# Graph layer on one core: column tiles staged at once, 74-row transfers split into 64 and 10, pads first, product one k by k

## The chip, the core and the metric

The kernel runs on one core of a Trainium2 chip. The metric is device time in microseconds (us) of one launch. The kernel before took 318.5 us (median of 3 runs, 312.01 to 319.82).

## What is computed

There are 1354 nodes with 512 features (`x`), a 0/1 adjacency `adj` with ones on its diagonal, and 10,000 index pairs. Cut to what matters, with the layer's inner names kept:

```python
# _L0_gnn_ref: attention over the pairs that are edges
q = (x[sub] @ Wq.T + bq).reshape(-1, 8, 64);  k = (x[obj] @ Wk.T + bk).reshape(-1, 8, 64)
att = ((q * k).sum(-1) / 8).T
scores = zeros((8, n, n)).at[:, sub, obj].set(att)
scores = where(adj == 0, -inf, scores);  diagonal = 1e-07
x1 = layernorm(x + softmax(scores, axis=2).sum(0) / 8 @ x)
# _L1_gnn_ref: Coefficient2 and A are both adj
B = (adj + adj.T) / 2 + eye;  dinv = B.sum(1) ** -0.5
out = layernorm(x1 + adj @ (dinv[:, None] * B * dinv[None, :]) @ x1)
```

## The kernel before

**Tiles and products.** The nodes are cut into C = 11 tiles of 128 rows, the last of which (TAIL) has 74. Three dense products run on PE, each as 11 output chunks i and 11 steps k, with float32 data cut into two float16 terms (`terms[:, 0]`, the high one, and `terms[:, 1]`, the low one). A chunk so costs 22 matmuls of 128x512, each with a weight load of its own.
- Product one multiplies the transposed adjacency (`at`, float16) by `x`. Chunks 0 to 5 (GROUP_A) go k by k (`together_step`, L587), so step k has 12 matmuls. Chunks 6 to 10 (GROUP_B) then go one after the other in hardware loops (`in_turn`, L598), 110 matmuls.
- Product two multiplies `bm` (adj plus its transpose plus 2 on the diagonal) by the normalised rows. Chunks 0 to 4 (AHEAD) go k by k, ten matmuls a step. Chunks 5 to 10 (BESIDE) go one by one at places put in by hand between the small matmuls of the sparse part (`bx_chunks`).
- The last product multiplies `at` by product two's result, again 132 matmuls k by k and 110 in turn.

**Sparse part.** Most scores are zero, so only the pairs that are edges need the attention. DVE turns the pairs into flat indices (L766 to L775), and POOL gathers one adjacency value for each of the 10,000 pairs by 79 indirect DMAs (`kept`, L408). DVE ranks the pairs that are kept (L890 to L895), with two one-column matmuls on PE between (L641, L642; called "the ranks" below). PE packs them by one-hot matmuls (L653, "the pack"), POOL gathers their rows of `x` (L423), PE makes q and k (L667 to L673), and a long chain of small DVE operations with small matmuls follows. It ends in a change of product two's result (`change_product`, L708), which the last product takes up. There is one tile of such pairs in this data.

**Staging.** SP issues nearly all DMAs, in program order. The 11 column tiles (`adj_t`, 128 x 1354 float32, 677 KB) pass through three slots of `stage` (L344), then the 11 row tiles (`adj`) through the same three (L359); each issue waits until the tile three before it has been cast to float16. ACT casts the even column tiles (L481), DVE the odd ones (L800). ACT casts the row tiles but 1, 3 and 5, which are DVE's (L834), and the casts sum the rows too. DVE then adds `at` to the row tile (L837) and the diagonal (L838). The diagonal of `adj` is loaded by two element-wise DMAs (L345, L346).

**Start.** DVE makes eleven pads by memsets (L743 to L753). SP waits for six of them and loads `x` in three pieces and the 74-row tile. DVE finds the largest |x| (L782, L786), PE transposes it (L612), DVE makes the scale of it on one partition, PE spreads it (L615), DVE copies it (L794). Then ACT makes the high terms and DVE the low ones (L803).

**The dense rows.** In three parts (PARTS: tiles 0 to 5, 6 to 8, 9 and 10) DVE combines product one with `x` (L857), takes statistics (L861), ACT takes roots (L504), DVE inverts (L813), ACT normalises (L510) and makes the high terms of product two (L516), DVE the low ones (L825). The terms of product two are written over those of product one. ACT's order is: row casts 0, 2, 4; product one's chunks 0 to 5 out of PSUM (L486, "evacuations"); row casts 6, 7, 8, chunk 6, casts 9 and 10, chunk 7; then the parts. DVE's order ends: part three, then the wait for the gather (`kept_in`) and the ranks. On PE the ranks stand after six of product two's eleven steps, the pack after nine.

## Time and profile before

| | us |
|---|---|
| median of 3 runs | 318.5 |
| lowest and highest | 312.01, 319.82 |
| the profiled execution, its own time | 310.63 |
| span of its profile, first to last instruction | 309.1 |
| PE busy / weight loads / DVE / ACT / POOL | 204.9 / 87.0 / 143.2 / 81.8 / 92.2 |

The profiled execution took 1.5 us more than its span and 7.9 us less than the median of the runs. Busy shares are averages over stages with quite different limits, so the page is only where the reading begins. "issue" names idle time of an engine for which the profile shows no wait. PEld is PE's weight load, which normally lies beside the matmul before it. PEclk is TensorE's granted clock: 1.00 is 2.4 GHz and 0.50 is 1.2 GHz.

### The profile page before, as it was taken

The numbers are of one execution on the slowest core, as the hardware profiler recorded it, in microseconds if no ns is written. First come the engines' busy times: TensorE is split into PE (matmuls) and PEld (weight loads), VectorE is DVE, ScalarE is ACT, GpSimd is POOL, SyncE is SP. The second block draws the span as 40 slices with busy tenths as digits, with TensorE's granted clock in tenths as the row PEclk, the third lists the DMA queues.
The fourth block names the chain that finished last, engine by engine and source line by source line (L and its number), as shares of the span: only waits on it lengthen the run. The fifth ranks groups of instructions, "written<-read, shape, count | busy, mean of one in ns | idle before, by whom it ended". The sixth has DMA issues, their size and how long they took to land.

```text
span 309.1 us, 2891 instructions
## 1 busy us (share of the span) xinstructions
PE 204.9 (66%) x874; PEld 87.0 (28%) x874; DVE 143.2 (46%) x351; ACT 81.8 (26%) x130; POOL 92.2 (30%) x107
## 2 busy tenths in 40 slices
PE   0019723222122229999949999999698799999980
PEld 0003300000000003444314474443244244444430
DVE  7557560780000000394599650028595653559431
ACT  1025631310000000472894102130401321216312
POOL 2777777777777710000000002006210100000000
PEclk9999955555555557999979977999989999999997
DMA  5937844982000000030898202004401460004211
GB/s 191 340 109 232 296 134 148 319 293 71 0 0 0 0 0 2 0 107 35 276 330 312 73 6 68 0 0 140 178 34 34 158 233 5 2 0 171 86 50 54
DMA packets 16623, 34.69 MB, mean 112 GB/s; under 512 B 5148, under 2 KB 5274, under 8 KB 16610
## 3 DMA queue, kind: packets, MB, share of 16 engines
q1 hardware_dynamic: 13074, 30.74, 29.1%
q0 software_dynamic: 3536, 3.79, 4.2%
q8 instruction: 6, 0.10, 0.1%
q14 instruction: 7, 0.06, 0.1%
HBM read 25.66 MB, written 8.86 MB: 112 GB/s over the span
## 4 chain that ended last, share of the span: by engine, by line
PE 49%; issue 28%; DVE 8%; ACT 7%; DMA 5%; DVEq 0%; POOLq 0%
PE ps L587 32%; PE ps L598 9%; DMA stage<-in_adj 3%; PE ps L673 2%; PE ps L653 2%; ACT u L486 2%; ACT xs L510 1%; PE ps L708 1%; ACT bm L493 1%; DMA work<-v_rows 1%; DMA v_rows<-work 1%; PE ps L670 1%; PE ps L683 1%; DVE stats L861 1%; ACT xs L576 1%
## 5 line engine op out<-in xcount | busy, mean ns | idle before, releaser
L587 PE MATMUL ps<-terms,at 128*128 128x512 f16 x264 | 74.8, 421 | 64.8 <-issue 61.0
L408 POOL DMA_INDIRECT kept<-in_adj_t,at_idx x79 | 78.4, 992 | 28.5 <-issue 23.8
L587 PEld LDWEIGHTS ps<-terms,at 128*128 128x128 f16 x264 | 26.6, 102 | 111.3 <-issue 83.2
L598 PE MATMUL ps<-terms,at 128*128 128x512 f16 x220 | 47.8, 379 | 0.0
L857 DVE SCALAR_TENSOR_TENSOR xs<-xs,ratio,u 128x512 f32<-128x512 f32 x11 | 7.6, 748 | 60.9 <-ACT u L486 60.8
L598 PE MATMUL ps<-terms,bm 128*128 128x512 f16 x132 | 31.0, 394 | 0.0
L587 PE MATMUL ps<-terms,bm 128*128 128x512 f16 x110 | 27.6, 416 | 4.7 <-DVE terms L825 4.7
L598 PEld LDWEIGHTS ps<-terms,at 128*128 x220 | 21.5, 98 | 26.0
L486 ACT ACTIVATE u<-ps,scale 128x512 f32<-128x512 f32 x11 | 6.8, 688 | 63.8 <-PE ps L587 63.8
L419 POOL CAST so_i<-slots 128x2 int32 x2 | 0.4, 190 | 75.6 <-DVE slots L926 75.6
L598 PEld LDWEIGHTS ps<-terms,bm 128*128 128x128 f16 x132 | 13.3, 101 | 17.6 <-issue 4.0
L587 PEld LDWEIGHTS ps<-terms,bm 128*128 128x128 f16 x110 | 11.4, 105 | 20.0 <-issue 9.8
L837 DVE TENSOR_TENSOR bm<-bm,at 128x1408 f16<-128x1408 f16 x11 | 9.8, 889 | 13.9 <-issue 9.5
L493 ACT ACTIVATE bm<-stage 128x1354 f16<-128x1354 f32 (+1 forms) x8 | 10.6, 1343 | 15.4 <-DMA stage<-in_adj 12.6
L540 ACT ACTIVATE u<-ps 128x512 f32<-128x512 f32 x11 | 6.0, 600 | 32.6 <-PE ps L587 17.9
L1106 DVE TENSOR_TENSOR u<-u,ps 128x512 f32<-128x512 f32 x11 | 7.5, 687 | 14.5 <-PE ps L708 14.5
L571 ACT ACTIVATE terms<-u,dinv_z 128x512 f16<-128x512 f32 x11 | 7.8, 721 | 21.1 <-DVE u L1106 21.1
L1121 DVE SCALAR_TENSOR_TENSOR xs<-ps,xs 128x512 f32<-128x512 f32 x11 | 7.4, 674 | 12.4 <-PE ps L598 8.9
L612 PE MATMUL ps<-ident,peak 128*1 128x128 f32 x1 | 0.4, 371 | 19.2 <-issue 19.2
L576 ACT ACTIVATE xs<-xs,nmr,rstd 128x512 f32<-128x512 f32 x11 | 8.9, 813 | 15.3 <-DVE nmr L1117 15.3
L475 ACT ACTIVATE terms<-xs,scale 128x512 f16<-128x512 f32 x11 | 7.3, 707 | 19.2 <-issue 19.2
L481 ACT ACTIVATE at<-stage 128x1354 f16<-128x1354 f32 (+1 forms) x6 | 8.0, 1327 | 15.3 <-DMA stage<-in_adj_t 14.4
(223 smaller groups left out, 208.8 us busy)
## 6 DMA issues: line engine op xcount, KB each, us to landing
stage<-in_adj_t SPq DMA_DIRECT2D x10, 677.0 KB
stage<-in_adj SPq DMA_DIRECT2D x10, 677.0 KB
u_rows<-u SPq DMA_DIRECT2D x10, 257.5 KB
x_rows<-xs SPq DMA_DIRECT2D x10, 256.0 KB
xs<-x_rows SPq DMA_DIRECT2D x10, 256.0 KB
out<-xs SPq DMA_DIRECT2D x10, 256.0 KB
xs<-in_x SPq DMA_DIRECT2D x2, 768.0 KB, 4.6
kept<-in_adj_t,at_idx POOLq DMA_INDIRECT x79
```

What stands on the lines that cost most here:

```text
L408: pool.indirect_dma_start(out=kept[:, c:c + 1], out_offset=None, in_=adj_flat, in_offset=bass.IndirectOffsetOnAxis(ap=at_idx[:, c:c + 1], ...
L481: act.activation(at[0:rows, k, 0:N], stg[0:rows, k % STAGES, 0:N], ACT.Copy, accum_out=col_a[0:rows, k:k + 1]).then_inc(at_even, 1)
L486: act.activation(u[:, i, 0:H], ps[:, bank, :], ACT.Copy, scale=scale[:, 1:2]).then_inc(ax_out, 1)
L493: act.activation(bm[0:rows, r, 0:N], stg[0:rows, n % STAGES, 0:N], ACT.Copy, accum_out=row_a[0:rows, r:r + 1]).then_inc(rows_s, 1)
L571: act.activation(terms[:, 0, i, :], u[:, i, 0:H], ACT.Copy, scale=dinv_z[:, i:i + 1]).then_inc(zt_hi, 1)
L576: act.activation(xs[:, i, :], xs[:, i, :], ACT.Identity, scale=rstd[:, i:i + 1], bias=nmr[:, i:i + 1]).then_inc(scaled, 1)
L587: m = pe.matmul(ps[:, i, :], matrix[:, k, i * P:(i + 1) * P], terms[:, s, k, :], start=first and s == 0, stop=last and s == 1)
L598: m = pe.matmul(ps[:, bass.ds(bank_of(i), 1), :].rearrange("p o d -> p (o d)"), matrix[:, k, bass.ts(i, P)], terms[:, s, k, :], start=(k = ...
L837: main(dve.tensor_tensor(bm[:, r, :], bm[:, r, :], at[:, r, :], ALU.add))
L857: dve.scalar_tensor_tensor(xs[:, i, :], xs[:, i, :], ratio[:, i:i + 1], u[:, i, 0:H], ALU.mult, ALU.add).then_inc(v_step, 1)
L1106: dve.tensor_tensor(u[:, i, 0:H], u[:, i, 0:H], ps[:, 6 + i % 2, :], ALU.add).then_inc(last_added, 1)
L1121: dve.scalar_tensor_tensor(xs[:, i, :], ps[:, i % 8, :], 1.0 / ZS, xs[:, i, :], ALU.mult, ALU.add).then_inc(y_added, 1)
```

## The change

- **Column tiles.** All 11 column tiles are issued at once, without waits, into homes of their own: four in `u`, five in `bm`, two in `stage`. The row tiles go to `stage` and `work`, and only an issue that reuses a home waits. The loads and casts see a tile's row as two halves of 677.
- **74-row transfers** (of `x`, `adj_t`, `adj`, `u`, `x1`, the output) go as one of 64 and one of 10 rows.
- **Pads.** SP waits for two pads only. DVE makes five pads and `ones`, then the indices in four operations instead of ten (they are clamped to the matrix instead of set to zero where a pair isn't used), and the other pads after. The diagonal is taken from `at` on DVE (`own_entries`), and the two element-wise DMAs go. `slot_cols` is copied by ACT instead of DVE.
- **Scale.** PE's transpose gives the maximum to all partitions, so the spreading matmul goes. `x` comes in pieces of 4, 3, 2 and 2 tiles.
- **Product one.** Both chunk groups go k by k, with no loop. GROUP_B's chunks 8, 9 and 10 take banks 3, 4 and 5. After each of its steps PE signals `ax_read`, and ACT may write over that step's terms.
- **Dense rows in two parts** (0 to 5, 6 to 10). ACT normalises a tile and makes its high term at once (`norm_and_high`): tiles 0, 1, 2, then the evacuations of chunks 6 to 10, then tiles 3, 4, 5, later 6 to 10. Row tiles 3 and 7 are DVE's. The diagonal is added to bm for several tiles at once.
- **Product two.** All eleven steps and three of the six other chunks stand ahead of the ranks on PE, one before the pack, one before q and k, and one in the last sparse loop, now ahead of that loop's small matmul.

ACT, from the row casts to product two's last high term, before:

```order
L493 ACTIVATE bm,row_a<-stage 128x1354 x3
L486 ACTIVATE u<-ps,scale 128x512 x6
...
L504 ACT_TABLE_LOAD
L504 ACTIVATE roots<-squares 128x2x6
L510 ACTIVATE xs<-xs,nmr,inverse 128x512 x6
L486 ACTIVATE u<-ps,scale 128x512 x3
L516 ACTIVATE terms<-xs,dinv_x 128x512 x6
L504 ACTIVATE roots<-squares 128x2x3
```

The same place of the changed kernel (L521 is the evacuation, L542 the normalisation, L549 the high term):

```order
L521 ACTIVATE u<-ps,scale 128x512 x6
...
L538 ACTIVATE roots<-squares 128x2x6
L542 ACTIVATE xs<-xs,nmr,inverse 128x512
L549 ACTIVATE terms<-xs,dinv_x 128x512
...
L521 ACTIVATE u<-ps,scale 128x512 x5
L542 ACTIVATE xs<-xs,nmr,inverse 128x512
L549 ACTIVATE terms<-xs,dinv_x 128x512
...
L538 ACTIVATE roots<-squares 128x2x5
```

The high terms of tiles 0 to 2 stood behind the evacuations of chunks 8 to 10 and now stand ahead of those of 6 to 10.

PE, from the end of product one to the pack (bm marks product two), before:

```order
L587 MATMUL ps<-terms,bm 128x512 x60
L641 MATMUL ps<-total16,above16 128x1
L642 MATMUL ps<-total16,ones16 128x1
L587 MATMUL ps<-terms,bm 128x512 x30
...
L653 MATMUL ps<-code,work 128x3 x16
```

PE at the same place of the changed kernel, with product one ahead of it:

```order
L645 MATMUL ps<-ident,peak 128x128
L619 MATMUL ps<-terms,at 128x512 x242
L619 MATMUL ps<-terms,bm 128x512 x110
L631 MATMUL ps<-terms,bm 128x512 x66
L682 MATMUL ps<-total,above 128x1
L683 MATMUL ps<-total,ones 128x1
L631 MATMUL ps<-terms,bm 128x512 x22
...
L692 MATMUL ps<-code,work 128x3 x16
```

The ranks (L641, now L682) had 60 matmuls of product two ahead of them and now have 176. The diff, cut to its core:

```diff
-X_LOADS = [(0, 3), (3, 7), (7, C)]
+X_LOADS = [(0, 4), (4, 7), (7, 9), (9, C)]
-PARTS = [(0, 6), (6, 9), (9, C)]
+PARTS = [(0, 6), (6, C)]
+TAIL_ROWS = [(0, 64), (64, TAIL)]
-STEPS_TO_RANKS, STEPS_TO_PACK = 6, 9
-BEFORE_QK, AFTER_QK, IN_LOOP2, IN_LOOP3, IN_LOOP4 = 1, 1, 1, 1, 1
-ROWS_V = (1, 3, 5)
+BEFORE_RANKS, BEFORE_PACK, BEFORE_QK, IN_LOOP4 = 3, 1, 1, 1
+ROWS_V = (3, 7)
+STAGE_T = [("u", 0), ("u", 1), ("u", 2), ("u", 3), ("bm", 0), ("bm", 1), ("bm", 2), ("bm", 3), ("bm", 4), ("stage", 0), ("stage", 1)]
+STAGE_R = [("stage", 2), ("work", 0), ("work", 1), ("work", 2), ("stage", 0), ("stage", 1), ("stage", 2), ("work", 0), ("work", 1), ("work", 2), ("stage", 0)]
...
-            return i if i < 8 else i - 3
+            return i if i < 8 else i - 5
...
-            sp.wait_ge(pads, 6)
+            sp.wait_ge(pads, 2)
...
             for k in range(C):
-                if k >= STAGES:
-                    j = k - STAGES
-                    sp.wait_ge(at_odd if j % 2 else at_even, j // 2 + 1)
-                rows = P if k < C - 1 else TAIL
-                sp.dma_start(stg[0:rows, k % STAGES, 0:N], adj_t[k * P:k * P + rows, :]).then_inc(stage_in[k % STAGES], 16)
-            sp.dma_start(a_ii[:, 0:C - 1].rearrange("p (c o) -> p c o", o=1), bass.AP(tensor=adj_t.tensor, offset=0, ap=[[N + 1, P], [P * (N + 1), C - 1], [1, 1]])).then_inc(aii_in, 16)
-            sp.dma_start(a_ii[0:TAIL, C - 1:C],
-                         bass.AP(tensor=adj_t.tensor, offset=(C - 1) * P * (N + 1), ap=[[N + 1, TAIL], [1, 1]])).then_inc(aii_in, 16)
+                for a, b in node_rows(k):
+                    sp.dma_start(staged(STAGE_T[k])[a:b, :, :], halves(adj_t[k * P + a:k * P + b, :])).then_inc(col_in[k], 16)
+            for r in range(C):
+                before = [q for q in range(r) if STAGE_R[q] == STAGE_R[r]]
+                if before:
+                    rows_cast(sp, before[-1])
+                elif STAGE_R[r] in STAGE_T:
+                    k = STAGE_T.index(STAGE_R[r])
+                    sp.wait_ge(at_odd if k % 2 else at_even, k // 2 + 1)
+                for a, b in node_rows(r):
+                    sp.dma_start(staged(STAGE_R[r])[a:b, :, :], halves(adj[r * P + a:r * P + b, :])).then_inc(row_in[r], 16)
...
-            for r in (0, 2, 4):
+            for r in ROWS_S[:6]:
                 adj_rows(r)
             for i in GROUP_A:
                 ax_evacuate(i, i)
+            for r in ROWS_S[6:]:
+                adj_rows(r)
             roots_of(0)
-            dense_norm(0)
-            ax_evacuate(8, ax_bank(8))
-            ax_evacuate(9, ax_bank(9))
-            ax_evacuate(10, ax_bank(10))
-            high_terms(0)
+            act.wait_ge(nmr_ready, 1)
+            for i in (0, 1, 2):
+                norm_and_high(i)
+            for i in GROUP_B:
+                ax_evacuate(i, ax_bank(i))
+            for i in (3, 4, 5):
+                norm_and_high(i)
...
-            pe.matmul(ps[:, 7, P:P + 2], ones[0:1, :], peak_i[0:1, 2:4].bitcast(f32), start=True, stop=True).then_inc(scale_row, 1)
...
-            in_turn(6, 8, lambda i: None, lambda i: i, at, ax_done)
-
-            in_turn(8, C, lambda i: pe.wait_ge(ax_out, i - 2), lambda i: i - 3, at, ax_done)
-            pe.wait_ge(ax_out, 5)
+            def bank_left(i):
+
+                if i >= 8:
+                    pe.wait_ge(ax_out, ax_bank(i) + 1)
+
+            for k in range(C):
+                m = together_step(k, k == 0, k == C - 1, bank_left, lambda k: None, at, ax_done, GROUP_B, ax_bank)
+                if k < C - 1:
+                    m.then_inc(ax_read, 1)
...
-            for k in range(0, STEPS_TO_RANKS):
-                pe.wait_ge(bm_ready, k + 1)
+            for k in range(C):
+                if k in (0, 6):
+                    pe.wait_ge(bm_ready, 1 if k == 0 else 3)
                 bx_step(k)
+            bx_chunks(0, BEFORE_RANKS)
 
             pe.wait_ge(base_in, 1)
...
-            two_way(0, 6)
+            for lo, hi in ((0, 6), (6, C - 1), (C - 1, C)):
+                own_entries(lo, hi)
+            two_way(0, 7)
+            add_identity(0, 6)
             dense_rows(0)
-            two_way(6, C)
             dense_finish(0)
+            two_way(7, C)
+            add_identity(6, C - 1)
+            add_identity(C - 1, C)
+            low_terms(0, 6)
             dense_rows(1)
-            low_terms(0, 2)
             dense_finish(1)
-            low_terms(2, 4)
-            dense_rows(2)
-            low_terms(4, 7)
-            dense_finish(2)
-            low_terms(7, C)
+            low_terms(6, C)
```

## Rows read from the trace of the kernel before

**Rows 1.** The chain of waits by total; engine, line waited for, us, times, longest.

```profile
PE ps L587 <- issue: 61.0, 31, 2.9
```

**Rows 2.** Windows: stretch, PE, PEld, DVE, ACT, POOL busy; PEclk, DMA share, GB/s.

```profile
30.00:35.00 5.00, 5.00 (x25) 2.29 (x24) 1.88 (x2) 2.65 (x4) 3.78 (x5) 1.00 0.82 286
75.00:80.00 5.00, 1.17 (x2) 0.21 (x2) 0.00 (x0) 0.00 (x0) 3.78 (x5) 0.50 0.02 0
```

**Rows 3.** Timeline of PE: start, us, line, count, idle before and releaser.

```profile
23.62 12.75 PE L587 MATMUL ps<-terms,at 128*128 128x512 f16 x48 [2.32 <-ACT at L481]
38.51 0.58 PE L587 MATMUL ps<-terms,at 128*128 128x512 f16 x1 [2.14 <-issue]
112.15 0.59 PE L587 MATMUL ps<-terms,at 128*128 128x512 f16 x1 [2.21 <-issue]
114.95 15.15 PE L587 MATMUL ps<-terms,at 128*128 128x512 f16 x54 [2.21 <-issue]
129.94 23.91 PE L598 MATMUL ps<-terms,at 128*128 128x512 f16 x110
```

**Rows 4.** Timeline of ACT and DVE at product one's step k = 4.

```profile
29.21 1.41 DVE L803 SCALAR_TENSOR_TENSOR terms<-xs,scale,terms 128x512 f16<-128x512 f32 x2
31.97 1.33 ACT L481 ACTIVATE at<-stage 128x1354 f16<-128x1354 f32 x1 [4.64 <-DMA stage<-in_adj_t]
```

**Rows 5.** Timeline of POOL: the first and the last of the 79 gathers.

```profile
7.86 1.22 POOL L408 DMA_INDIRECT kept<-in_adj_t,at_idx  x1 [4.76 <-DVE at_idx L775]
109.06 0.94 POOL L408 DMA_INDIRECT kept<-in_adj_t,at_idx  x1 [0.30 <-issue]
```

**Rows 6.** Timeline of DVE at the start: the last maximum, the scale.

```profile
16.59 2.29 DVE L782 TENSOR_REDUCE peak<-xs 128x1 f32<-128x2048 f32 x1 [4.24 <-DMA xs<-in_x]
21.34 0.16 DVE L794 COPY scale<-ps 128x2 f32<-128x2 f32 x1 [0.74 <-PE ps L615]
```

**Rows 7.** Timeline of PE from product two to the change of its result.

```profile
158.51 14.46 PE L587 MATMUL ps<-terms,bm 128*128 128x512 f16 x60 [4.66 <-DVE terms L825]
172.93 0.18 PE L641 MATMUL ps<-total,above 128*128 128x1 f16 x1
179.51 5.00 PE L653 MATMUL ps<-code,work 128*128 128x3 f16 x79
195.49 1.04 PE L667 MATMUL ps<-ident,gath 128*128 128x128 f32 x8
205.73 4.91 PE L598 MATMUL ps<-terms,bm 128*128 128x512 f16 x22
241.30 1.04 PE L708 MATMUL ps<-dz,stage 128*128 128x512 f16 x4 [0.82 <-DVEq L1097]
```

**Rows 8.** Groups by line: busy us, mean ns of one, idle before.

```profile
L486 ACT ACTIVATE u<-ps,scale 128x512 f32<-128x512 f32 x11 | 6.8, 688 | 63.8 <-PE ps L587 63.8
L510 ACT ACTIVATE xs<-xs,nmr,inverse 128x512 f32<-128x512 f32 x11 | 8.1, 802 | 3.9 <-DVEq L820 3.9
L516 ACT ACTIVATE terms<-xs,dinv_x 128x512 f16<-128x512 f32 x11 | 7.1, 713 | 0.1
L857 DVE SCALAR_TENSOR_TENSOR xs<-xs,ratio,u 128x512 f32<-128x512 f32 x11 | 7.6, 748 | 60.9 <-ACT u L486 60.8
L861 DVE BATCH_NORM_STATS2 stats<-xs 128x6 f32<-128x512 f32 x11 | 6.8, 681 | 0.1
```

**Rows 9.** Chain that ended last: the wait for row tile 10, which has 74 rows.

```profile
134.21 10.75 DMA stage<-in_adj
```

**Rows 10.** Waits of SP's queue, and a full 128-row transfer's us to landing.

```profile
SPq L68 <- DMA out<-xs: 5.0, 1, 5.0
v_rows<-work POOLq DMA_DIRECT2D x1, 256.0 KB, 2.4
```

**Rows 11.** Timeline of POOL: the second gather of the kept pairs' rows.

```profile
187.85 0.95 POOL L423 DMA_INDIRECT gath<-in_x,so_i  x1 [0.30 <-issue]
gath<-in_x,so_i POOLq DMA_INDIRECT x4, 3.7
```

More of the change, by code:

```diff
@@ L102, in build, with staged, node_rows, halves @@
         row_x0 = words[:, 18 * P + 4 * H:18 * P + 5 * H]
-        stg = stage[:, :].rearrange("p (s n) -> p s n", s=STAGES)
+        homes = {
+            "stage": stage[:, :],
+            "work": work[:, :].bitcast(f32),
+            "u": u[:, :, :].rearrange("p c d -> p (c d)"),
+        }
+        def staged(place):
+            home, slot = place
+            if home == "bm":
+                return bm[:, 2 * slot:2 * slot + 2, 0:N].bitcast(f32)
+            step = NP if home == "stage" else N
+            return homes[home][:, slot * step:slot * step + N].rearrange("p (w n) -> p w n", w=2)
+        def node_rows(i):
+            return [(0, P)] if i < C - 1 else TAIL_ROWS
+        def halves(row):
+            return row.rearrange("p (w n) -> p w n", w=2)
+        def landed(i):
+            return 16 * len(node_rows(i))
+        def columns_in(eng, k):
+            eng.wait_ge(col_in[k], landed(k))
+        def rows_in(eng, r):
+            eng.wait_ge(row_in[r], landed(r))
         w_sb = stage[:, 0:2 * HC * H].rearrange("p (w c n) -> p w c n", w=2, c=HC)
@@ L488, in adj_rows @@
             def adj_rows(r):
-                n = C + r
                 rows = P if r < C - 1 else TAIL
-                act.wait_ge(stage_in[n % STAGES], 16 * (n // STAGES + 1))
-                act.activation(bm[0:rows, r, 0:N], stg[0:rows, n % STAGES, 0:N], ACT.Copy,
+                rows_in(act, r)
+                if r == 0:
+                    act.wait_ge(at_odd, 5)
+                if r == C - 1:
+                    act.wait_ge(pads, 8)
+                act.activation(halves(bm[0:rows, r, 0:N]), staged(STAGE_R[r])[0:rows, :, :], ACT.Copy,
                                accum_out=row_a[0:rows, r:r + 1]).then_inc(rows_s, 1)
-            for r in (0, 2, 4):
-                adj_rows(r)
-            for i in GROUP_A:
-                ax_evacuate(i, i)
             def roots_of(m):
@@ L553, in _ @@
                 act.activation(k_sb, ps[:, 6, :], ACT.Copy).then_inc(l1_k_sb, 1)
-            for i in AHEAD[1:]:
+            for i in range(early, C - IN_LOOP4):
                 bx_evacuate(i)
@@ L566, in _ @@
                 with act.If(t < 1):
-                    for i in BESIDE[-IN_LOOP4:]:
+                    for i in range(C - IN_LOOP4, C):
                         bx_evacuate(i)
@@ L579, in _, with together_step @@
         def _(pe):
-            def together_step(k, first, last, bank_free, ready, matrix, done, chunks=GROUP_A):
+            def together_step(k, first, last, bank_free, ready, matrix, done, chunks=GROUP_A, bank_of=lambda i: i):
                 ready(k)
@@ L656, in _ @@
             pe.wait_ge(bias_in, 32)
-            for k in range(STEPS_TO_PACK, C):
-                bx_step(k)
             pe.wait_ge(l1_slots, tiles)
-            bx_chunks(0, BEFORE_QK)
+            bx_chunks(BEFORE_RANKS + BEFORE_PACK, BEFORE_QK)
             with pe.Fori(0, tiles) as t:
@@ L771, in _, with pieces @@
+            def pieces(n):
+                (lo, hi), arrived = X_LOADS[n], x_in[n]
+                dve.wait_ge(arrived, 16 if hi < C else 16 + landed(C - 1))
+                dve.tensor_reduce(peak[:, 1 + n:2 + n], xs[:, lo:hi, :].rearrange("p c d -> p (c d)"), AX.X, ALU.max,
+                                  apply_absolute_value=True).then_inc(v_step, 1)
+                main.n += 1
+            pieces(0)
             main(dve.tensor_tensor(ok[:, :], pg[:, :, 0], pg[:, :, 1], ALU.mult))
             main(dve.tensor_tensor(ok2[:, :], pf[:, :, 0], pf[:, :, 1], ALU.not_equal))
+            for n in range(1, len(X_LOADS)):
+                pieces(n)
@@ new lines, in _ @@
+            dve.sem_inc(scale_ready, 1)
+            main(dve.tensor_scalar(terms[:, 0, 0, :], xs[:, 0, :], scale[:, 0:1], None, ALU.mult))
+            for k in range(C):
+                if k:
+                    dve.wait_ge(x_hi, k)
+                dve.scalar_tensor_tensor(terms[:, 1, k, :], xs[:, k, :], scale[:, 0:1], terms[:, 0, k, :],
+                                         ALU.mult, ALU.subtract).then_inc(x_lo, 1)
+                if k == 0:
+                    main(dve.tensor_scalar(scale[:, 1:2].bitcast(i32), peak_i[:, 1:2], float((254 - TOP) * (1 << 23)), None, ALU.add))
+                if (k + 1) % 2 and k + 1 < C:
+                    columns_in(dve, k + 1)
+                    dve.tensor_scalar(halves(at[:, k + 1, 0:N]), staged(STAGE_T[k + 1]), 1.0, 0.0, ALU.mult, ALU.add,
+                                      accum_out=col_a[:, k + 1:k + 2]).then_inc(at_odd, 1)
```

232 lines of the change are left out of this document (107 added, 125 removed).

## The prediction

> **What bounds the kernel now.** I read the waits first: PE idles 61.0 us in 31 pieces with no releaser, only "issue" [rows 1]. The windows show where: at 30 to 35 us PE is wholly busy at 2.4 GHz, at 75 to 80 us it does two matmuls in 5 us at 1.2 GHz, while DVE and ACT do nothing, DMA is at 0.02 and only POOL gathers [rows 2]. PE's timeline gives the outline [rows 3]: the first 48 matmuls of product one, steps k = 0 to 3, take 12.75 us; then come 30 single matmuls from 38.51 to 112.15, mostly 2.80 us apart (2.21 idle and 0.59 busy); from 114.95 the rest of group A runs together, and group B's 110 take 23.91, 0.217 us each. Product one ends at 129.94 + 23.91 = 153.85, 130.2 us after it began; at 0.217 its 242 matmuls would want 53. So about 75 us of the span are this **drip**, and everything dense behind it waits. Its data were there: the low terms of k = 3 and 4 are done at 30.6 and the cast of column tile 4 at 33.3 [rows 4], over 3 us before PE stopped at 36.37 (23.62 + 12.75).
>
> Behind product one the ranks come at 172.93, the pack at 179.51, q and k from 195.49 to 205.73, the change of product two at 241.30 [rows 7], and the last product and output fill the remaining 67.8 us. The gathers last from 7.86 to 110.0 [rows 5]; they are long done at the ranks.
>
> **The cause of the drip** decides the forecast, and no row names it. It isn't the gathers alone: PE ran its 48 matmuls at full pace beside them. The clock follows, since 1.2 GHz costs 0.43 us a matmul, not 2.80. What the rows do show is that the drip begins exactly at a step's border, the first at which PE had used up what it had been given: its instructions for step 4 are held by waits on the low terms and on column tile 4, freed only 3 us before, since that tile had to wait for a staging slot. I take this as its condition: PE must catch up with its own instruction stream while the gathers run. In the changed kernel it doesn't catch up (below).
>
> **The parts, from the profiled execution's span of 309.1.**
>
> *Start and product one.* The index part is moved ahead of two big pads and cut from ten operations to four, so the gathers start some 2.4 us earlier: six operations and their gaps at about 0.28, 1.7, and 0.7 of pads. They take 102 us, so they land near 109.5. The last piece of x has landed when its maximum starts at 16.59 and takes 2.29; the scale is there at 21.50 [rows 6]. Now the 74-row tile doesn't trail, the last piece has 2 tiles instead of 4 (half of 2.29), and the spreading matmul with its copy, 0.9 us, goes; the first terms no longer wait on ACT. I put PE's start at 16.9 instead of 23.62: bounds 14 and 22. Tiles then arrive without slots, one in about 2.1 us (677 KB at some 330 GB/s, the 286 GB/s of a stretch with idle slots being the low end [rows 2]); a step wants 12 x 0.217 = 2.6 us. PE so never catches up with its tiles. The sum for product one is 4.7 us for the first 11 matmuls at 1.2 GHz, 231 x 0.2175 = 50.2, and 1.5 for banks 3 to 5, which wait until ACT is through its casts of row tiles: 56.4, end at **73.3 instead of 153.85, -80.6**. The row casts and the part sums have up to 110 us of idle DVE and ACT before, and now about 25 us before group A ends; 11 row tiles come in 23 us, each 1.3 us of ACT or 1.6 of DVE, so they fit with little to spare: up to 5 us more.
>
> *Product one to the ranks.* Before: 4.66 idle, then 60 matmuls in 14.46 [rows 7], 19.1 in all. After: the terms of tiles 0 to 2 are ready when product one ends, so the 4.66 go. Steps 0 to 5 take 60 x 0.217 = 13.0, to 86.3. ACT meanwhile has five evacuations and tiles 3 to 5: 5 x 0.69 + 3 x (0.80 + 0.71) from 71.5 [rows 8], so DVE's low term 5 is done about 80.5. Only behind it in DVE's order stands part two: small operations 1.2, 5 x 0.75, 5 x 0.68, 1.3, root and inverses 1.3, then ACT's 1.51 and a low term 0.75: step 6 can start at 92.9. PE idles 6.5 us and falls to 1.2 GHz; steps 6 to 10 take 8 x 0.427 + 42 x 0.217 = 12.5, to 105.4. Three chunks, 66 x 0.217 = 14.4, end at 119.8, and only then do the ranks run. That is 46.5, **+27.4**. The gathers' landing at 109.5 is 10 us inside of it; this costs something only if product one keeps its drip, when they have long landed.
>
> *Ranks to the change.* The pack ends at 184.51, 11.6 after the ranks [rows 7], behind steps that now stand elsewhere. The five one-hots of DVE that feed it end about 9 us after the ranks and bound it: -1.4. Before, PE had a step and a half and a chunk between pack and q, k: 11.0 us. Now it has one chunk (4.8) and then waits for the gathered rows, which before landed at 187.85 + 3.7 = 191.6, 7.1 after the pack's end [rows 11]: -3.9. From q and k to the change is 45.8 us [rows 7], a chain of small operations; the chunks that lay in it go, but none held it. PE idles in it now and its small matmuls run at 1.2 GHz: some 12 of about 0.3 us become twice as long, +3 (0 to 6; the one chunk left may hold the last small matmul by 2).
>
> *End.* SP's last wait is 5.0 us for the 74-row store; a full 128-row transfer of 256 KB landed in 2.4 [rows 10]: -2.6 (0 to -3.6). The same shows for row tile 10, whose 74 rows ACT waited 10.75 us for [rows 9]. The Trainium skill's page "DMA: Bandwidth & Descriptors" (section "Why a DMA increments its semaphore by 16 and not by 1") says that the engines used are the largest number up to 16 that divides the rows: 2 for 74, 16 for 64, 10 for 10. By that rule the two stores take under the 2.4 us of a full tile plus one more issue, so the sum would be the same within 0.5.
>
> Sum: -80.6 + 27.4 - 1.4 - 3.9 + 3.0 - 2.6 = -58.1; span 251.0, and with the 1.5 us around it **252.5 us**. If the drip has varied between runs (the median is 7.9 above the profiled execution), it leaves no such difference once gone.
>
> **Rivals.**
> 1. *The drip stays (slower).* Place: PE's product one. For it: the gathers, their number and their pace are untouched; PE's instructions are the same up to there; and nothing in the change is aimed at PE's issue. It decides if what starts the drip is the count of instructions or the gathers' length and not the catching up. PE would come out near 112, group B end near 150.5 (-3.4 instead of -80.6), and the 176 matmuls now ahead of the ranks are pure delay, since the gathers have landed: -3.4 + 27.4 - 1.4 - 3.9 + 3.0 - 2.6 = +19.1, 328.2 and 1.5: **330 us**. The Trainium skill's page "Runtime: NRT & Kernel Launch" (section "Instruction fetch mechanics") says that straight code is streamed ahead and only taken branches outside of the window stall it. By that rule straight product one should not drip; the trace disagrees, with 30 single matmuls in straight code. It therefore gives no help that unrolling group B ends it, and speaks for this rival.
> 2. *A shorter drip.* It starts when PE meets its first late tile or bank, at about 49 us, and lasts until the gathers end near 108. Group B instead of A drips: some 80 of 110 matmuls are left at 110, product one ends at 128 instead of 73, and the rest follows as in rival 1: 309.1 + (128 - 153.85) + 22.5 = 305.8, **307 us**. Anything from 265 to 320 belongs here.
> 3. *The start isn't as quick.* Without a drip, column tiles at 250 GB/s come every 2.7 us, casts of rows push group B by 5 more and the sparse chain keeps 6 us of the slow clock: 252.5 + 8 + 3 = **264 us**. I keep it inside the forecast's own range, 244 to 265.
>
> **How the numbers follow.** Forecast with its own range 0.57, rival 1 0.31, rival 2 0.12. About 2% is what a measurement of this kernel can tell from no change. Rival 2 lies two thirds faster by over that, a third within it or slower; so faster 0.57 + 0.07 = 0.64, same 0.04, slower 0.32. The range reaches from 244 to rival 1 and the 7.9 us by which the median exceeds the profiled execution, cut to 336.
>
> **What would show it.** Right: no single matmuls 2.8 us apart in product one, PE at 2.4 GHz from 22 to about 86 us, product one over near 73, a wait of 5 to 8 us before step 6, the ranks near 120, q and k near 137, the last store's wait near 2.5. Wrong: the same "issue" idle beside the gathers (rival 1 if the ranks stand near 197, rival 2 if between), or a gather that ends after 120 and holds the ranks. If the drip goes and the time isn't near 252, the terms behind product one are mis-sized.

## The result: slower, and the profile after

The changed kernel takes 331.22 us (median of 10 runs, 327.7 to 332.95) where the kernel before takes 315.26 (10 runs, 312.01 to 319.89): a ratio of 1.0547, interval 1.0492 to 1.0603. Here and below a ratio leaves out runs over 1.5% above the fastest of the same kernel, so it isn't the quotient of the medians. The profiled execution took 327.63 us with a span of 326.1, against 310.63 and 309.1. The forecast was 252.5, and rival 1, "the drip stays", said 330.

The page of the changed kernel, its span in 40 slices of 8.2 us, tenths busy, and the granted clock under it:

```profile
PE   0087325431122399999939999894517399999992
POOL 5777787777777100000000000202601100000000
PEclk9999655555555559999969999699556779999997
DMA  6999994000000000097143000200711072001412
```

PE starts early and is mostly idle from slice 5 to slice 14, where POOL's gathers end; the loads are done at slice 7. The wait that led the reading before is there again, of the same size as [rows 1]:

```profile
PE ps L619 <- issue: 60.9, 39, 2.5
```

The same windows as [rows 2]. At 30 to 35 us PE, wholly busy before, is now at 1.39 of 5 us: the drip has come earlier. DMA's busy share is 1.03 instead of 0.82, though it moves 247 GB/s in these 5 us and 286 before.

```profile
30.00:35.00 5.00, 1.39 (x5) 0.29 (x3) 3.47 (x5) 2.65 (x4) 4.05 (x4) 1.00 1.03 247
75.00:80.00 5.00, 1.17 (x2) 0.21 (x2) 0.00 (x0) 0.00 (x0) 3.77 (x4) 0.50 0.02 0
```

PE's timeline (start, us, line, count, idle before and its releaser), to be laid beside [rows 3] and [rows 7]:

```profile
17.59 12.41 PE L619 MATMUL ps<-terms,at 128*128 128x512 f16 x47 [2.48 <-issue]
31.21 0.38 PE L619 MATMUL ps<-terms,at 128*128 128x512 f16 x1 [1.21 <-issue]
...
109.16 0.59 PE L619 MATMUL ps<-terms,at 128*128 128x512 f16 x1 [2.21 <-issue]
111.95 2.71 PE L619 MATMUL ps<-terms,at 128*128 128x512 f16 x4 [2.21 <-issue]
115.45 34.76 PE L619 MATMUL ps<-terms,at 128*128 128x512 f16 x148 [0.79 <-issue]
150.06 13.11 PE L619 MATMUL ps<-terms,bm 128*128 128x512 f16 x60
168.87 12.52 PE L619 MATMUL ps<-terms,bm 128*128 128x512 f16 x50 [5.70 <-DVE terms L855]
181.22 14.41 PE L631 MATMUL ps<-terms,bm 128*128 128x512 f16 x66
195.47 0.17 PE L682 MATMUL ps<-total,above 128*128 128x1 f16 x1
...
212.68 1.04 PE L704 MATMUL ps<-ident,gath 128*128 128x128 f32 x8
...
260.44 2.92 PE L735 MATMUL ps<-dz,stage 128*128 128x512 f16 x6 [5.57 <-DVEq L1151]
```

PE does 47 matmuls without a break, 48 before; then come singles and pieces of 2 or 4, with singles 2.80 us apart in the end, until 4.7 us after POOL's last gather; then the rest of product one runs at full pace. The first and last gather, to be compared with [rows 5], lie 3.1 and 2.7 us earlier:

```profile
4.73 1.16 POOL L438 DMA_INDIRECT kept<-in_adj_t,at_idx  x1 [1.63 <-DVE at_idx L780]
106.33 0.94 POOL L438 DMA_INDIRECT kept<-in_adj_t,at_idx  x1 [0.30 <-issue]
```

The wait for the last store, 5.0 us in [rows 10], is 1.4:

```profile
SPq L71 <- DMA out<-xs: 1.4, 1, 1.4
```

### The profile page after: what moved, and what is told of

The parts are those of the page before. It is cut to its first block, busy times and chain, and to the rows that moved or that the text cites. A ratio compares the mean times of both kernels' runs of the same rounds, so it can differ in the third digit from the quotient of the medians.

```text
span 326.1 us, 2803 instructions
## 1 busy us (share of the span) xinstructions
PE 213.7 (66%) x872; PEld 88.6 (27%) x872; DVE 139.4 (43%) x329; ACT 85.9 (26%) x132; POOL 92.6 (28%) x107
## 4 chain that ended last, share of the span: by engine, by line
PE 61%; issue 21%; DVE 12%; ACT 3%; DMA 2%; DVEq 1%; ACTq 0%
PE ps L619 35%; PE ps L631 17%; PE ps L710 2%; DVE peak L804 2%; PE ps L735 2%; DMA xs<-in_x 2%; PE ps L692 1%; PE ps L719 1%; DVE xs L906 1%; DVE stats L910 1%; ACT u L521 1%; ACT xs L542 1%; ACT terms L549 1%; PE ps L707 1%; ACT xs L608 0%
## 5 line engine op out<-in xcount | busy, mean ns | idle before, releaser
L619 PE MATMUL ps<-terms,at 128*128 128x512 f16 x374 | 103.7, 419 | 62.1 <-issue 60.9
L619 PEld LDWEIGHTS ps<-terms,at 128*128 128x128 f16 x374 | 37.9, 102 | 126.7 <-issue 90.3
L906 DVE SCALAR_TENSOR_TENSOR xs<-xs,ratio,u 128x512 f32<-128x512 f32 x11 | 7.5, 748 | 73.3 <-ACT u L521 73.3
L521 ACT ACTIVATE u<-ps,scale 128x512 f32<-128x512 f32 x11 | 6.6, 695 | 84.0 <-PE ps L619 84.0
L631 PE MATMUL ps<-terms,at 128*128 128x512 f16 x110 | 23.9, 379 | 0.0
L855 DVE SCALAR_TENSOR_TENSOR terms<-xs,dinv_x,terms 128x512 f16<-128x512 f32 x11 | 8.1, 750 | 16.8 <-ACT terms L549 16.8
L631 PEld LDWEIGHTS ps<-terms,at 128*128 x110 | 10.7, 98 | 13.0
L1175 DVE SCALAR_TENSOR_TENSOR xs<-ps,xs 128x512 f32<-128x512 f32 x11 | 7.4, 673 | 12.4 <-PE ps L631 8.9
L735 PE MATMUL ps<-dz,stage 128*128 128x512 f16 x22 | 7.7, 445 | 5.6 <-DVEq L1151 5.6
L826 DVE SCALAR_TENSOR_TENSOR terms<-xs,scale,terms 128x512 f16<-128x512 f32 x11 | 8.2, 750 | 5.6 <-issue 3.7
L542 ACT ACTIVATE xs<-xs,nmr,inverse 128x512 f32<-128x512 f32 x11 | 8.9, 806 | 1.5 <-DVEq L850 1.5
```

Source lines behind the costliest of these rows:

```text
L521: act.activation(u[:, i, 0:H], ps[:, bank, :], ACT.Copy, scale=scale[:, 1:2]).then_inc(ax_out, 1)
L542: act.activation(xs[:, i, :], xs[:, i, :], ACT.Identity, scale=inverse[:, 0, i:i + 1], bias=nmr[:, i:i + 1]).then_inc(x1_ready, 1)
L619: m = pe.matmul(ps[:, bank_of(i), :], matrix[:, k, i * P:(i + 1) * P], terms[:, s, k, :], start=first and s == 0, stop=last and s == 1)
L631: m = pe.matmul(ps[:, bass.ds(bank_of(i), 1), :].rearrange("p o d -> p (o d)"), matrix[:, k, bass.ts(i, P)], terms[:, s, k, :], start=(k = ...
L735: m = pe.matmul(ps[:, 6 + c % 2, :], bm_e[:, c * P:(c + 1) * P], dz[:, s, :], start=(s == 0), stop=(s == 1))
L826: dve.scalar_tensor_tensor(terms[:, 1, k, :], xs[:, k, :], scale[:, 0:1], terms[:, 0, k, :], ALU.mult, ALU.subtract).then_inc(x_lo, 1)
```

## The experiments

**First question: what does the drip hang on?** Theory A: on the gathers, whatever PE does. Theory S: PE is given a fixed stock of instructions at the program's start. Theory I: only new straight code comes slowly beside the gathers. Theory J: the gathers slow every PE instruction, looped or not. Four kernels, all made from the one before.

*e1_no_gather*:

```diff
-            for c in range(EC):
+            for c in range(0):
                 pool.indirect_dma_start(out=kept...
```

> The kernel before without its 79 gathers; the gathered values are set to zero by a memset, so no pair is kept and the sparse part works on an empty tile (still one tile, all instructions run). Theory A (the drip is tied to the gathers): no single matmuls 2.8 us apart, product one ends near 80 us instead of 154, time near 310.6 - 75 = 236 us. Theory B (the drip is tied to the place in PE's instruction stream, whatever POOL does): product one still ends at 150 or later, time within 3 us of 310. Theory C (it needs PE to catch up with late tiles, as the prediction held) doesn't tell this run from A.

Measured: 246.29 us, span 244.8. PE's timeline has no single; but chunks 8 to 10 wait for ACT, which is behind its row casts (the last wait is 6.24), so product one ends at 89.7 rather than near 80, and the time is 10 us above what was expected with theory A. Theory B, whose time was near 310, falls.

```profile
23.59 31.17 PE L587 MATMUL ps<-terms,at 128*128 128x512 f16 x132 [2.33 <-ACT at L481]
54.60 9.66 PE L598 MATMUL ps<-terms,at 128*128 128x512 f16 x44
82.95 6.75 PE L598 MATMUL ps<-terms,at 128*128 128x512 f16 x22 [6.24 <-ACT u L486]
```

*e2_half_gather*: the loop is `range(40)`.

> The kernel before with 40 of its 79 gathers; the other columns of the gathered values are set to zero, so about half of the kept pairs are missed. The gathers end near 7.9 + 40 x 1.29 = 59.5 us instead of 110. Theory A: the drip ends about 5 us after them, near 64 us instead of 115, product one near 116 us, time near 310.6 - 42 = 269 us (the drip makes a little progress per us). Theory B: unchanged, near 310 us.

Measured: 268.24 us. The last of the 40 gathers ends at 60.3 and PE is at full rate from 63.87, as its timeline shows. The drip starts as before and ends with the gathers, 3.6 us behind the last. Product one ends at 106.6 rather than near 116, and what lies behind it takes 160.1 us instead of 155.2, so the time fits the expectation better than its terms do.

```profile
23.38 13.18 PE L587 MATMUL ps<-terms,at 128*128 128x512 f16 x48 [2.32 <-ACT at L481]
...
61.77 0.59 PE L587 MATMUL ps<-terms,at 128*128 128x512 f16 x1 [2.22 <-issue]
63.87 19.02 PE L587 MATMUL ps<-terms,at 128*128 128x512 f16 x74 [1.51 <-issue]
```

*e3_dummies*:

```diff
             pe.wait_ge(consts, 6)
+            for n in range(60):
+                pe.matmul(ps[:, 6, 0:P], ident16[:, :], ident16[:, :], start=True, stop=True)
             pe.wait_ge(peak_found, 1)
```

> The kernel before with 60 extra pairs of weight load and matmul (128x128 identity times itself into an unused bank) on PE ahead of the wait for the maximum, at about 3 us, when PE is idle. Theory S (a stock of about 100 instructions is handed out fast at the start and the rest comes slowly while the gathers run): the stock is used up by the extra 120, so product one drips from its first matmuls on, at 23 us or among the extra ones, and does fewer than the 48 fast ones. Theory C (PE has to catch up with late tiles of the data): the extra ones cost nothing and the drip starts after 48 matmuls again, near 36 us. Time under S: the drip ends with the gathers at 115 us, but fewer matmuls of product one are done by then, about 40 fewer x 0.22 = 9 us slower, near 320 us. Under C within 2 us of 310.

Measured: 314.96 us (the kernel before, run beside it, 314.63), with 47 matmuls at full pace from 23.47 and the first single at 37.90. 60 matmuls more, each with its weight load, had no effect, so theory S falls.

*e4_loop_a*:

```diff
-            for k in range(C):
-                pe.wait_ge(at_odd if k % 2 else at_even, k // 2 + 1)
-                together_step(k, k == 0, k == C - 1, ...)
-            in_turn(6, 8, lambda i: None, lambda i: i, at, ax_done)
+            pe.wait_ge(at_even, 6)
+            pe.wait_ge(at_odd, 5)
+            pe.wait_ge(x_lo, C)
+            in_turn(0, 8, lambda i: None, lambda i: i, at, ax_done)
```

> The kernel before with product one's chunks 0 to 5 also in the hardware loop, chunk by chunk, 22 matmuls a turn, after a wait for all column tiles (near 52 us). Theory I (new straight code comes slowly while the gathers run, code in a loop that PE already holds runs fast): after a slow first turn the loop runs at 0.22 to 0.43 us per matmul beside the gathers, product one ends between 105 and 130 us and the time is near 265 to 285 us. Theory J (the gathers slow every PE instruction, looped or not): product one does about 25 matmuls between 52 and 113 us and ends near 160 us, time near 318 us.

Measured: 315.34 us (the kernel before, run beside it, 314.63). Chunks 0 to 7 in the hardware loop drip too, here from their 45th matmul:

```profile
51.51 12.53 PE L598 MATMUL ps<-terms,at 128*128 128x512 f16 x44 [30.46 <-issue]
66.11 0.38 PE L598 MATMUL ps<-terms,at 128*128 128x512 f16 x1 [2.06 <-issue]
...
117.86 40.65 PE L598 MATMUL ps<-terms,at 128*128 128x512 f16 x177 [0.81 <-issue]
```

PE begins at 51.5 with every tile and term there, never catches up with any data, and drips all the same. This is the run that the prediction's cause does not survive. The drip begins 44 to 48 matmuls (12.4 to 13.2 us in these runs) after PE's steady work begins, be that at 17.6, 23.5 or 51.5, and ends with the gathers. Theory I falls and theory J holds: loop or straight code is the same. The Trainium skill's page "Runtime: NRT & Kernel Launch" (section "Instruction fetch mechanics") has straight code streamed ahead, with stalls only at taken branches that leave the window. Without gathers (e1) the straight code and the loops do run without "issue" waits; beside them both drip, for which the page gives no reason, and the measurement decides.

**Second question: were the other terms right?**

*e5_after_no_gather*, the changed kernel with the edit of e1:

> The changed kernel without its 79 gathers (the gathered values are set to 0, so fewer pairs count as kept; all other work stays). Theory 'the terms were right and only the drip's cause was wrong': product one runs without single matmuls, ends near 73 to 78, ranks near 120 to 125, span 248 to 258 (my own sum gave 251.0 with no drip). Rival 'the rest of the sum was wrong too' (tiles or row casts hold product one): product one ends past 90, span over 265. If the kernel before without gathers (244.8) is faster than this one, the piled-up product two costs more than the early start saves, drip or not.

Measured: 250.81 us, span 249.3 (the forecast sum: 251.0).

```profile
17.73 55.24 PE L619 MATMUL ps<-terms,at 128*128 128x512 f16 x242 [2.46 <-DVE terms L826]
72.80 13.11 PE L619 MATMUL ps<-terms,bm 128*128 128x512 f16 x60
91.62 12.71 PE L619 MATMUL ps<-terms,bm 128*128 128x512 f16 x50 [5.70 <-DVE terms L855]
104.16 14.41 PE L631 MATMUL ps<-terms,bm 128*128 128x512 f16 x66
118.41 0.17 PE L682 MATMUL ps<-total,above 128*128 128x1 f16 x1
```

Product one is one run of 242 and ends at 72.8 (forecast 73.3), the wait before step 6 is 5.7 (6.5), the ranks stand at 118.4 (119.8). But the kernel before without its gathers has a span of 244.8: with neither drip nor gathers the change loses 4.5 us, for it wins 16.9 us by the end of product one pays 26.5 between there and the ranks for the work piled up, and wins 5.1 behind them.

*e6_after_ranks_early* puts that work back:

```diff
+TO_RANKS = 8
...
-            for k in range(C):
+            for k in range(TO_RANKS):
...
                 bx_step(k)
-            bx_chunks(0, BEFORE_RANKS)
...
             pe.matmul(ps[:, 5, 1:2], ones16[:, :], total16[:, :], start=True, stop=True).then_inc(base_done, 1)
-            bx_chunks(BEFORE_RANKS, BEFORE_PACK)
+            for k in range(TO_RANKS, C):
+                bx_step(k)
```

and has two chunks before q and k, one behind and one in each of the three loops, with ACT's evacuations moved to match.

> The changed kernel with the ranks after eight steps of product two, the pack after its eleven steps, and the six other chunks where they lay before (2 ahead of q and k, 1 behind, 1 in each of the three loops). Theory 'the 176 matmuls ahead of the ranks are pure delay once the drip stays': ranks near 175.5 instead of 195.5, q and k near 198 instead of 212.7, the change of product two near 243 to 246 instead of 260.4, span 309 to 312, about 311 to 314 in all, so as fast as the kernel before. Rival 'the chunks cost the same wherever they stand' (the sparse chain is lengthened by what is put back into it): ranks earlier, but the change of product two stays above 254 and the span above 320.

Measured: 315.16 us (10 runs), 1.0091 of the kernel before (1.0057 to 1.0125), where the changed kernel is 1.0547. So the placement is most of the loss, as rival 1 had it, but e6 isn't quite as fast as the kernel before. The profiled span is 314.3: ranks at 178.34, 17.1 earlier (expected 20, but product one ended at 152.8 in this run and the ranks then wait for DVE), q and k at 202.40 (expected 198), the change of product two at 248.00, 12.4 earlier. These and the span lie 2.0 to 4.4 us above what was expected. The rival's bounds (254 and 320) are both undercut.

```profile
178.34 0.18 PE L684 MATMUL ps<-total,above 128*128 128x1 f16 x1 [0.84 <-DVE total L956]
...
248.00 2.92 PE L745 MATMUL ps<-dz,stage 128*128 128x512 f16 x6 [5.57 <-DVEq L1161]
```

**Third question: what in the gathers does it, and can PE be spared?** Theory I: the indirect form. Theory D: any stream of small DMAs. Theory R: PE has a stock that fills again when the gathers rest. Theory N: a short rest gives nothing.

*e8_direct*:

```diff
-                pool.indirect_dma_start(out=kept[:, c:c + 1], out_offset=None, in_=adj_flat,
-                                        in_offset=bass.IndirectOffsetOnAxis(ap=at_idx[:, c:c + 1], axis=0)).then_inc(kept_in, 16)
+                pool.dma_start(out=kept[:, c:c + 1], in_=adj_t[c * P % (P * (C - 1)):c * P % (P * (C - 1)) + P, c:c + 1]).then_inc(kept_in, 16)
```

> The kernel before with each of the 79 indirect gathers replaced by a plain POOL DMA of 128 single values (128 descriptors of 4 bytes as before, but no indices; the values are not the right pairs', so other pairs count as kept). Theory I 'it is the indirect form': no drip, product one in one run, span 245 to 255. Theory D 'it is any stream of small DMAs issued by POOL': the drip is there for as long as these DMAs go on; at 1.25 us each the span stays at 305 to 315, at some 0.9 us each it ends near 80 and the span is 275 to 290.

Measured: 245.83 us, span 244.3, no drip. POOL's row and PE's:

```profile
7.88 42.61 POOL L408 DMA_DIRECT2D kept<-in_adj_t  x79 [4.78 <-DVE at_idx L774]
23.82 31.07 PE L586 MATMUL ps<-terms,at 128*128 128x512 f16 x132 [2.32 <-ACT at L480]
```

79 DMAs in 42.6 us are a denser stream than the gathers', and the page counts as many packets as for the kernel before (16,623, of which 5,148 are under 512 bytes). PE ran 27 us beside them, twice the time after which it would drip. It isn't the number of small DMAs but the indirect form, or the scattered addresses that come with it: the direct DMAs read regularly spaced values, so this run doesn't part the two.

*e7_blocks*:

```diff
                 pool.indirect_dma_start(out=kept[:, c:c + 1], ...).then_inc(kept_in, 16)
+                if c % 8 == 7:
+                    for _ in range(3):
+                        pool.iota(rest, pattern=[[1, NP]], base=0, channel_multiplier=0, **imp).then_inc(rested, 1)
+                        rests += 1
+                        pool.wait_ge(rested, rests)
```

> The kernel before with its gathers in blocks of 8 and, after each block, three idle POOL instructions of about 1.3 us with a wait behind each (some 4 to 5 us of rest, nine times), so the gathers end near 150 instead of 110. Theory R 'PE has a stock of some 48 matmuls that is filled again as soon as the gathers rest': few or no single matmuls 2.8 us apart, product one ends at 85 to 100, the ranks then wait for the gathers at about 153, span 275 to 292. Theory N 'no refilling during such a short rest, the drip lasts until the gathers are over': singles until 152, product one ends near 190, span 345 to 352. In between (a few full-rate matmuls after each rest) the number of matmuls in each burst gives the rate of refilling.

Measured: 289.48 us, with later gathers and yet 23 us less than the kernel before. PE's timeline has no single, product one ends at 92.3, and the ranks wait 37.6 us for the gathers:

```profile
23.51 31.00 PE L595 MATMUL ps<-terms,at 128*128 128x512 f16 x132 [2.32 <-ACT at L489]
...
149.03 0.19 PE L649 MATMUL ps<-total,above 128*128 128x1 f16 x1 [37.64 <-DVE total L900]
```

**With rests, is the change worth its cost?** Four kernels with the same edit: `range(1)` or `range(3)` idle instructions after every 8 or 16 gathers.

*e9_after_8_1*:

> The changed kernel, complete, with one idle POOL instruction (1.36 us, with a wait behind it) after every 8 gathers. The gathers then end near 119 to 122. Theory R1 'even a short rest refills PE's stock, as in the run with rests of 4.1 us': product one in one run from 17.6 to 73, ranks at 119 to 123 (where PE comes at 118.4 anyway), span 250 to 256, 251 to 258 in all. Theory R2 'refilling takes some us, so 1.4 us give only a few matmuls': bursts of a few full-rate matmuls after each rest and singles between, product one ends at 100 to 150, span 280 to 325.

Measured: 256.08 us (4 runs, 254.49 to 257.74), 0.82 of the kernel before (0.8112 to 0.8289). PE's timeline has one break in product one, 2.10 us of waiting for a bank that ACT empties, so it ends at 76.3 rather than 73. Then POOL's round the first rest:

```profile
17.61 31.55 PE L627 MATMUL ps<-terms,at 128*128 128x512 f16 x136 [2.46 <-DVE terms L834]
51.26 25.03 PE L627 MATMUL ps<-terms,at 128*128 128x512 f16 x106 [2.10 <-ACT u L529]
...
124.03 0.18 PE L690 MATMUL ps<-total,above 128*128 128x1 f16 x1 [1.20 <-DVE total L954]
```

```profile
13.79 0.94 POOL L441 DMA_INDIRECT kept<-in_adj_t,at_idx  x1 [0.31 <-issue]
14.74 1.32 POOL L445 IOTA gath_t<- 128x1408 f16 x1
16.34 1.17 POOL L441 DMA_INDIRECT kept<-in_adj_t,at_idx  x1 [0.27 <-issue]
```

At a rest 1.60 us lie between two gathers, nine times, instead of the usual 0.30.

*e11_before_8_1*:

> The kernel before with the same short rest of one idle POOL instruction after every 8 gathers. With R1: no singles, product one ends near 90, ranks wait for the gathers until 124 to 127, span 262 to 268; so against the changed kernel with the same rests it is 8 to 16 us slower, that is, the change gains once PE is not held. With R2: singles between bursts, span 285 to 330. If the changed kernel with rests is not faster than this one, the early start is worth nothing even without the drip.

Measured: 265.55 us (4 runs, 265.3 to 266.24), 0.8509 (0.8445 to 0.8574). The two intervals don't meet: with PE no longer held the change gains, 254.5 against 263.8 in span. The ranks of e11 wait 16.0 us for the gathers, those of e9 1.2:

```profile
126.59 0.18 PE L649 MATMUL ps<-total,above 128*128 128x1 f16 x1 [16.01 <-DVE total L900]
```

The 176 matmuls that the change puts there fill just this wait. Without the gathers (e5 against e1) there is none, and they cost.

*e12_after_8_3*:

> The changed kernel, complete, with three idle POOL instructions (4.1 us) after every 8 gathers, the rest that is known to take the drip away in the kernel before. No singles, product one ends at 73, PE has done its part of product two at 118.4 and waits for the gathers, which end near 148: ranks at 146 to 149, span 277 to 281. It says whether the long rests take the drip away in the changed kernel too, and what each us of later gathers costs.

Measured: 283.94 us, span 282.4, no single; ranks at 147.19 after 25.57 us of idle. That is 1.4 above the range. The two chunks of 22 between the ranks and q and k take 7.66 and 7.71 us there, and 4.91 and 6.34 in e9, 4.1 us more; the granted clock is 0.63 from 147 to 155 us, where e9's is 1.00 behind its ranks.

*e10_after_16_3*:

> The changed kernel, complete, with three idle POOL instructions (4.1 us) after every 16 gathers; 16 gathers take 20 us, in which PE could do 80 matmuls, more than the 48 that it does before it drips. Theory 'a stock of some 48 matmuls, whole again after each rest': in each block some 48 to 55 fast matmuls and then 2 to 4 singles, product one ends at 85 to 100, ranks at 125 to 130 behind the gathers, span 257 to 266. Theory 'the drip needs more than 16 gathers without a rest': no singles at all, product one ends at 73, ranks at 125 to 127, span 256 to 259. Theory 'one rest is worth only a few matmuls': product one ends past 120.

Measured: 261.96 us, span 260.1. The span lies in the first theory's range, but none of the three fits whole: the first 136 matmuls ran together, so the 49th brought nothing; near 73 us come five pieces of 1 to 4 matmuls with idle "issue" of up to 1.04 us between, and product one ends at 80.1. Blocks of 16 are at the edge, and "a stock of 48" is too simple.

**What in a rest does it, and how much is one worth?**

*e13_after_8_landed*:

```diff
+                if c % 8 == 7:
+                    pool.wait_ge(kept_in, 16 * (c + 1))
```

> The changed kernel, complete, with no idle instruction: after every 8 gathers POOL only waits until these 8 have landed (the last run's final gather landed 1.5 us after its end, so about 1.5 us per block). Theory T 'what frees PE is time in which no gather is made, however it comes': product one in one run, ranks at 122 to 126, 253 to 259 us in all. Theory W 'an idle instruction of POOL is needed': the drip is back, 320 to 331 us.

Measured: 273.98 us (4 runs), 0.8769 (0.8659 to 0.8879). No drip, so an idle instruction isn't needed. The size was missed: the wait is 1.65 to 1.76 us late in the program, but up to 6.93 while the tiles load, as POOL's timeline shows, so the gathers end at 135.6 and PE waits 17.0 us at the ranks.

```profile
19.48 0.95 POOL L438 DMA_INDIRECT kept<-in_adj_t,at_idx  x1 [4.71 <-DMA kept<-in_adj_t,at_idx]
...
36.72 0.95 POOL L438 DMA_INDIRECT kept<-in_adj_t,at_idx  x1 [6.93 <-DMA kept<-in_adj_t,at_idx]
...
115.72 0.95 POOL L438 DMA_INDIRECT kept<-in_adj_t,at_idx  x1 [1.75 <-DMA kept<-in_adj_t,at_idx]
```

*e14_after_8_tiny*: the idle instruction is 128x128.

> The changed kernel, complete, with an idle POOL instruction of 128x128 (0.23 us) instead of 128x1408 (1.33 us) after every 8 gathers: the rest is then about 0.5 us, the gathers end near 111 to 113, ahead of PE's 118.4 at the ranks. Theory S 'a break of any length will do': product one in one run, span 249 to 252, 251 to 254 us in all. Theory L 'the break has to have some length (over 0.5 us)': singles or short bursts between, product one ends past 90, 270 to 330 us.

Measured: 330.87 us (4 runs), 1.0617 (1.0526 to 1.0708): the whole drip is back, though 0.54 us lie between the gathers at each rest. After every 8 gathers a break has to be longer than 0.54 us; 1.60 is enough.

```profile
14.69 0.25 POOL L445 IOTA gath_t<- 128x128 f16 x1
15.22 0.96 POOL L441 DMA_INDIRECT kept<-in_adj_t,at_idx  x1 [0.27 <-POOL gath_t L445]
```

*e15_one_rest*: the changed kernel with the edit of e7 with `if c == 31`, one rest at 46.4 to 50.5.

> The changed kernel, complete, with one single rest of 4.1 us, behind gather 32, at about 45 to 49 us, when PE has dripped since 30. What PE does behind it sizes what one rest gives. Theory 48: a burst of about 48 matmuls (12 us), then singles again from 61 to 112, product one ends near 140, 318 to 322 us. Theory 'a rest gives more than it starts with' (blocks of 16 gathers did not bring the drip back at their 49th matmul): a burst of over 100 matmuls, product one ends at 105 to 128, 290 to 308 us. Theory 'once broken it stays away': one run from the rest on, product one ends near 90, 262 to 275 us.

Measured: 319.8 us, which the first theory's range holds by chance; the trace is another story. PE's timeline, then ACT's:

```profile
48.11 0.59 PE L627 MATMUL ps<-terms,at 128*128 128x512 f16 x1 [2.21 <-issue]
50.21 20.79 PE L627 MATMUL ps<-terms,at 128*128 128x512 f16 x84 [1.52 <-issue]
108.88 1.03 PE L627 MATMUL ps<-terms,at 128*128 128x512 f16 x2 [37.87 <-ACT u L529]
```

```profile
48.10 1.33 ACT L539 ACTIVATE bm<-stage 128x1354 f16<-128x1354 f32 x1
...
90.60 0.69 ACT L529 ACTIVATE u<-ps,scale 128x512 f32<-128x512 f32 x1 [41.08 <-remote]
96.93 0.69 ACT L529 ACTIVATE u<-ps,scale 128x512 f32<-128x512 f32 x1 [5.64 <-remote]
```

After the rest PE does 84 matmuls without a break and then stands before banks that ACT has not emptied. ACT's last cast began at 48.1, the chunks it was to evacuate were done by the end of PE's burst at 71.0, and it takes the first at 90.6 and the next ones 5.6 to 6.3 us apart, at 0.69 us of work each. The gathers last until 109.8. I read this as ACT held in PE's place, since by the trace PE had finished all that ACT waits for; PE's signals reaching ACT late would look the same, and no further run tests it. While PE itself drips, ACT and DVE are not held: in the changed kernel DVE takes 7.9 us from the first `at` addition (L866) at 42.98 to L895 at 50.87, and just as long in e5, 41.12 to 49.02; ACT's row casts there start at 44.30, 46.09 and 47.82, in e9 at 44.02, 45.68 and 47.47. One rest is worth at least 84 matmuls to PE.

## Why the prediction was wrong, step by step

**The reading of what bounds the kernel was right.** The drip is what bounds it: with nothing but rests added, the spans fall from 309.1 to 263.8 (e11) and from 326.1 to 254.5 (e9).

**The step that failed is "The cause of the drip".** It took as its condition that PE must catch up with its own instruction stream. The argument against the gathers alone was that PE had run 48 matmuls beside them at full pace. That is how the drip begins in every run that has it from the start: 44 to 48 matmuls run first. That the 48th of the kernel before was the last of a step was chance: the changed kernel and e3 stop after 47 and e14 after 46, inside of a step (e4's 44 are two whole chunks). What the runs showed in its place is that the unbroken train of indirect gathers starts and keeps the drip, with no late data needed: e4 drips with all data ready, e1 doesn't drip without gathers, e2's drip ends with them, and e9 and e11 have none once the train is broken. In the sum this is the term of -80.6, which measured -3.8. How the gathers hold PE stays open.

**The sum, with the drip and without it:**

| term | forecast | changed kernel | without gathers (e5) |
|---|---|---|---|
| product one, with its start | -80.6 | 150.06 - 153.85 = -3.8 | 72.80 - 153.85 = -81.0 |
| product one to the ranks | +27.4 | 45.4 - 19.1 = +26.3 | 45.6 - 19.1 = +26.5 |
| ranks to q and k | -5.3 | 17.2 - 22.6 = -5.4 | 17.3 - 22.6 = -5.3 |
| q and k to the change of product two | +3.0 | 47.8 - 45.8 = +2.0 | 48.0 - 45.8 = +2.2 |
| the change to the end | -2.6 | 65.7 - 67.8 = -2.1 | 65.6 - 67.8 = -2.2 |
| sum | -58.1 | +17.0 | -59.8 |

Each term but the first holds within 1.1 us. In the changed kernel the first came out near rival 1's -3.4; its sum of +19.1 was 2.1 too high. The second term hit closely in part by a slip: the steps given from DVE's low term at 80.5 to the start of step 6 add up to 93.7, not 92.9. e5's step 6 starts at 91.62.

**Start.** 17.59 for 16.9. The gathers begin 3.1 us earlier for 2.4; their cadence has not changed.

**Slow clock in the sparse chain.** +3.0 was 1 us too much. The small matmuls do run at 1.2 GHz now (granted clock 0.50 from 238 to 248 us): the pair of 128x128 at L724 takes 0.80 us, the same pair before (L692) 0.49.

**The last store.** Its wait went from 5.0 to 1.4, the far bound of -3.6 rather than -2.6, but the stretch as a whole gained 2.1.

**The runner-up.** For rival 1 spoke that nothing in the change is aimed at PE's issue; that was the stronger argument, and 0.31 was too little for it. The Trainium skill's rule on straight code (the section named under e4) was rightly given no weight for the forecast: straight product one dripped.

**The spread between runs** doesn't bear out that it comes from the drip: e14, with the whole drip, varies by 1.0 us over four runs, e9 and e11, without it, by 3.2 and 0.9. The kernel before varies by 8.5 us over the seven runs beside e9, and the record doesn't show why.

## What to carry to other kernels

An engine that issues one instruction in a fixed few us while the profile names no releaser may be held from outside: look for what runs just as long on another engine, and try that away, before costing what lies on its own path. An early start or added cover is worth nothing while such a holder stands, and what was moved ahead of a later step is then pure delay. Long trains of indirect gathers should be broken: 1.3 us of idle after every 8 took 15% off the kernel before (e11) and 75 us off the changed one (e9).

## What the hardware showed that was not expected

- 79 indirect gathers in an unbroken train, 1.25 us apart, held PE to a matmul every 2.80 us for most of it (0.7 to 3.5 at other times) and its weight loads with it, with DMA at 0.02 of its share; as many direct DMAs of 128 single values, 0.54 us apart, did not.
- The hold sets in 44 to 48 matmuls (11.5 us in e15 to 13.2 in e2) after PE's steady work begins. PE is at full rate 3.6 (e2) to 7.1 us (e4) after the last gather ends, 4.7 in the changed kernel.
- Breaks of 1.60 us between gathers after every 8 take it away, breaks of 0.54 do not, and a wait for landing does as well as an idle instruction. Breaks of 4 us after every 16 leave a trace of it.
- It seems to hold ACT once PE stands still (e15, one run), while DVE and ACT kept their pace beside a dripping PE (the changed kernel against e5 and e9).
- What the gathers and the engines share is not shown by any run. Every execution on record has a span and a granted clock, so each was traced, and none shows whether the drip is there without tracing. The break's least length between 0.54 and 1.60 us was not tried.
